# A vision block on one core: the first third of the embedding split by chunk, an early table load, and an earlier pixel request

### Which function is being tuned?

```python
h = patches(x) @ W.T + b + pos                         # [64, 196, 256]
n = layernorm(h)
h = h + softmax(causal(n @ qk @ n.T / 16)) @ n @ ov
n = layernorm(h)
prev = shift_by_one_token(n)
xr, xk = mu_r * n + (1 - mu_r) * prev, mu_k * n + (1 - mu_k) * prev
h = h + sigmoid(xr @ W_r.T) * (relu(xk @ W_k.T) ** 2 @ W_v.T)
```

### What was edited?

ScalarE makes a four-column copy into a spare tile before it waits for any data. The first third of weights and pixels is split by single chunks, on ScalarE, VectorE and TensorE's waits; two new semaphores stand for its first chunk. SyncE asks for pair 1's pixels when the second third of pair 0's has landed, instead of the last.

```diff
+        spare = sb("spare", [TT, 4])
...
+        s_zh0, s_zl0, s_spare = sem("first_chunk_high"), sem("first_chunk_low"), sem("spare_written")
... SyncE
-                sp.wait_ge(s_first[PG - 1], 16)
+                sp.wait_ge(s_first[1], 16)
                 sp.dma_start(pix[1][:], x[1]).then_inc(s_pix[1], 16)
... ScalarE
-                act.wait_ge(s_const, 4)
-                for g in range(PG):
+                act.wait_ge(s_const, 2)
+                copy(spare[:], minus_half[:]).then_inc(s_spare, 1)
+                for c in range(2):
+                    act.wait_ge(s_wp[0], 16)
+                    copy(WpH[:, c, :], raw_p[0][:, c, :]).then_inc(s_wph, 1)
+                    act.wait_ge(s_first[0], 16)
+                    copy(patH[0][:, c, :], pix[0][:, c, :]).then_inc(s_zh0 if c == 0 else s_zh[0], 1)
+                for g in range(1, PG):
                     act.wait_ge(s_wp[g], 16)
                     copy(WpH[:, 2 * g:2 * g + 2, :], raw_p[g]).then_inc(s_wph, 1)
... VectorE
-                for g in range(PG):
+                for c in range(2):
+                    dve.wait_ge(s_wph, c + 1)
+                    low(WpL[:, c, :], raw_p[0][:, c, :], WpH[:, c, :]).then_inc(s_wpl, 1)
+                    dve.wait_ge(s_zh0 if c == 0 else s_zh[0], 1)
+                    low(patL[0][:, c, :], pix[0][:, c, :], patH[0][:, c, :]).then_inc(s_zl0 if c == 0 else s_zl[0], 1)
+                for g in range(1, PG):
                     two = slice(2 * g, 2 * g + 2)
-                    dve.wait_ge(s_wph, g + 1)
+                    dve.wait_ge(s_wph, g + 2)
... TensorE
-                for g in range(PG):
-                    pe.wait_ge(s_wpl, g + 1)
+                for c in range(2):
+                    pe.wait_ge(s_wpl, c + 1)
+                    pe.wait_ge(s_zl0 if c == 0 else s_zl[0], 1)
+                    for m in range(DC):
+                        embed(At(0), m, (c,), ())
+                for g in range(1, PG):
+                    pe.wait_ge(s_wpl, g + 2)
                     for m in range(DC):
                         embed(At(0), m, (2 * g, 2 * g + 1), (g,) if m == 0 else ())
```

### Where does the old version spend its time?

One profiled execution on the slowest core, in us unless ns is written; L12 is line 12 of the kernel. 1 busy time (PEld: TensorE's weight loads), 2 busy tenths in 40 slices (PEclk: granted clock), 3 DMA queues, 4 the chain that ended last, 5 costly groups with the idle time before them and its releaser, 6 DMA issues.

```text
span 803.4 us, 17873 instructions
## 1 busy us (share of the span) xinstructions
PE 788.9 (98%) x5552; PEld 774.3 (96%) x5552; DVE 692.8 (86%) x1789; ACT 572.1 (71%) x1321; POOL 413.3 (51%) x386
## 2 busy tenths in 40 slices
PE   8999999999999999999999999999999999999986
PEld 8899999999999999999999999999999999999976
DVE  4889998898888898888898888998888898888995
ACT  4756767766777766777766677767687767776775
POOL 2232455555565555565545565555554545554574
PEclk9999999999999999999999999999999999999999
DMA  8422333233341323432324331333423324221211
GB/s 285 132 81 81 92 112 56 88 83 108 110 109 39 99 84 110 110 96 50 105 80 110 110 84 56 97 93 110 110 72 68 101 89 110 50 51 12 80 43 60
DMA packets 28298, 72.63 MB, mean 90 GB/s; under 512 B 9712, under 2 KB 15984, under 8 KB 24304
## 3 DMA queue, kind: packets, MB, share of 16 engines
q1 hardware_dynamic: 21776, 34.08, 17.8%
q10 hardware_dynamic: 6496, 38.23, 14.6%
HBM read 59.30 MB, written 12.99 MB: 90 GB/s over the span
## 4 chain that ended last, share of the span: by engine, by line
PE 94%; DVE 3%; POOL 1%; issue 1%; DMA 1%; ACT 0%; DVEq 0%; ACTq 0%
PE psD L1036 14%; PE psD L1037 14%; PE psD L1038 14%; PE psA L1036 11%; PE psA L1037 11%; PE psA L1038 11%; PE psB L1038 4%; PE psB L1036 4%; PE psB L1037 4%; PE psB L1074 3%; PE psC L1157 2%; PE psB L1132 2%; DMA kk<-in_L_tok_W 1%; DVE psC L841 0%; DVE psC L853 0%
## 5 line engine op out<-in xcount | busy, mean ns | idle before, releaser
L1036 PE MATMUL psD<-patH,WpH 128*128 128x392 f32 x384 | 138.3, 360 | 1.6 <-DVE patL L704 1.6
L373 POOL TENSOR_TENSOR kkL<-kk,kkH 128x392 fp32r<-128x392 f32 x62 | 64.5, 1041 | 141.6 <-ACT kkH L430 141.6
L1038 PE MATMUL psD<-patH,WpL 128*128 128x392 f32 x384 | 130.6, 340 | 0.0
L1037 PE MATMUL psD<-patL,WpH 128*128 128x392 f32 x384 | 130.6, 340 | 0.0
L388 POOL TENSOR_TENSOR gate<-gate,h2T 128x392 f32<-128x392 f32 x62 | 80.9, 1307 | 48.6 <-DVE gate L884 48.5
L494 ACT ACTIVATE P<-P,neg_max 98x98 f32<-98x98 f32 (+1 forms) x128 | 52.2, 417 | 54.0 <-DVE patL L704 49.9
L342 POOL TENSOR_TENSOR patL<-pix,patH 128x784 fp32r<-128x784 f32 x32 | 60.6, 1893 | 51.5 <-ACT patH L430 51.5
L373 POOL TENSOR_TENSOR xkL<-xk,xkH 128x392 fp32r<-128x392 f32 x62 | 64.8, 1048 | 40.5 <-ACT xkH L430 40.5
L430 ACT ACTIVATE patH<-pix 128x784 fp32r<-128x784 f32 x96 | 76.3, 858 | 4.3 <-DMA pix<-in_x 4.3
L430 ACT ACTIVATE xnTH<-psB 128x392 fp32r<-128x392 f32 x64 | 31.9, 499 | 64.1 <-DVE psB L769 63.6
L1036 PEld LDWEIGHTS psD<-patH,WpH 128*128 128x128 f32 x384 | 72.2, 188 | 2.4 <-issue 1.7
(11 more groups left out here) (136 smaller groups left out, 2821.5 us busy)
## 6 DMA issues: line engine op xcount, KB each, us to landing
pix<-in_x ACTq DMA_DIRECT2D x30, 1176.0 KB, 6.1
rowY<-lineY SPq DMA_DIRECT2D x31, 392.0 KB, 4.0
out<-gate SPq DMA_DIRECT2D x31, 392.0 KB, 6.1
rowX<-lineX SPq DMA_DIRECT2D x31, 196.0 KB, 3.8
pix<-in_x SPq DMA_DIRECT2D x3, 392.0 KB, 5.0
pix<-in_x SPq DMA_DIRECT2D x1, 1176.0 KB, 5.2
lineX<-rstdX SPq DMA_DIRECT2D x31, 1.5 KB
lineY<-rstdY_shift SPq DMA_DIRECT2D x31, 3.1 KB
```

What stands on the lines that cost most here:

```text
L373: pool.tensor_tensor(o[:, c, :], full[:, c, :], high[:, c, :].bitcast(F32), ALU.subtract).then_inc(s_done, 1)
L1036: pe.matmul(o, lh, rh, start=first, stop=False)
L1037: pe.matmul(o, lh, rl, start=False, stop=False)
L1038: return pe.matmul(o, ll, rh, start=False, stop=last)
```

### How long did it take before?

| | before |
|---|---|
| median of 3 runs | 805.59 us (805.2 to 806.54) |
| the profiled execution's own time | 804.96 us |
| span of the profiled execution | 803.4 us |
| TensorE busy | 788.9 us (98%) |
| VectorE busy | 692.8 us (86%) |
| ScalarE busy | 572.1 us (71%) |
| GpSimd busy | 413.3 us (51%) |
| TensorE's share of the chain of waits | 94% |

### What happened to the run time?

About level: a run takes 0.21% more time than it did.

The changed kernel takes 807.85 us (median of 16 runs, 806.32 to 809.29) against 805.48 us before (median of 16 on the same chip, 805.04 to 806.71): a ratio of 1.0021, 95% interval 1.0013 to 1.0029. It is slower, by 1.70 us in the mean (807.47 against 805.77 us).

A forecast was written before the change was run, and what follows sets the result against it. The prediction took the kernel as bound by TensorE, busy 98% of the span, with only the prologue affected: 805.59 us less 0.1 to 0.4 us gave 805.3 us, between 804.3 and 806.2.

The forecast's parts named there:

- the prologue gives nothing: Prologue: TensorE starts 1.2 us sooner, but the second third stays at 11.36 us; perhaps 0.1 to 0.2 us left as gain.
- the earlier pixels of the second pair: Prologue: pixels come perhaps 1.3 us sooner, but their last third waits behind the weights' centring until 17.73 us; no gain.
- the sum: Whole kernel: 805.59 less 0.1 to 0.4 us, the 0.4 if the later gap shrinks too; about 805.3 us.
- that nothing else changes: Outside the prologue: TensorE is busy 98% of the span, so the change matters only where it idles, in the prologue.

### Why was the prediction wrong?

The forecast was 805.3 us, within 804.3 to 806.2, with a chance of 0.05 for slower by over 0.2%; the changed kernel takes 807.85 us, against 805.48 us before. The forecast took the prologue as the only place where the change acts. The main cause of the loss is elsewhere: the change declares a small tile ahead of the others, and the loop, whose lines it leaves alone, takes 0.93 us longer for that.

**Right: the prologue gives nothing.** It was said that TensorE would start 1.2 us sooner, at 7.8 us where its warm-up transposes end, and then wait for the second third of the embedding, whose start would stay at 11.36 us, because its weights land 6.5 us after their issue whatever ScalarE does. TensorE started at 7.43 instead of 9.01 us, and on the second third at 11.36 us in both kernels; the weights landed 6.5 us after issue in both. The averages of the weights, too, came when they did before (VectorE takes them up at 17.74 against 17.73 us), so the earlier pixels of the second pair bought nothing. Of the 0.1 to 0.4 us that the sum still took off, the two profiled executions show 0.05 us: the first loop step reaches the same product at 116.72 instead of 116.77 us.

**Wrong: that nothing else changes.** The sum had only terms of the prologue. It left out the declaration of a small tile, which moves every tile behind it by 32 bytes. In a loop where TensorE never waits (busy 580.00 of 580 us), 24 steps went from 582.27 to 583.20 us, 0.93 us more. Declaring that tile alone in the kernel before gave the same 583.2 us; all edits with the tile declared last gave 582.27 us. This term is shown in both directions.

**Missing term: time outside the span.** The execution's own time exceeds the span from the first to the last profiled instruction by 1.90 us with the edits and by 1.57 us without, 0.33 us more. The excess stays when the tile is declared last, and three semaphores that nothing uses do not bring it, so it comes with the changed instructions or with their use of the semaphores; with which of them was not tried.

**Missing term: the granted clock.** The forecast saw the idle move from in front of the first third (1.22 us) to in front of the second (1.56 us) and priced it at nothing. In 10 of 16 runs of the changed kernel, and by their times in 7 of 16 before, the clock fell to half for a while. With 806.47 against 805.21 us for the runs without a fall, the mean's 1.70 us splits into 0.93 us of loop, 0.33 us outside the span, and 0.44 us that is left for the runs with falls. Whether the change makes them more frequent is open: 10 of 16 against 7 of 16 may be chance, and with the tile alone, where the prologue is that of the kernel before, it was 5 of 10. Because more than half of its runs had the fall, the median moved by 2.37 us, more than the mean.

That the prologue's idle brings the fall on is supported, not shown. In three traced executions the clock fell to 0.50 close behind an idle of 2.01 to 2.19 us, for about 3.4 us; filling the idle with transposes left 1 such run in 11 where there had been 5. But in one execution of the kernel before with the tiles behind its weights moved, TensorE idled 2.50 us there and kept its clock. The Trainium skill, "TensorE: Matmul & The Clock Gate", section "HAM oscillation — how this bites in real kernels", has idle gaps of TensorE bring its clock down to half; the falls traced here agree with that, each behind an idle of 2.01 to 2.19 us, and the 2.50 us without a fall shows that an idle of that size does not always do it. The length of the idle is not the edit's alone: the forecast had the warm-up transposes end at 7.79 us in every case, but in eight traces they ended between 6.73 and 7.79 us, as the clock rose from its lower level (1.2 GHz) to the upper one (2.4 GHz) between 5.05 and 7.23 us. In the three executions that fell it had risen at 5.77 to 5.95 us; in the filled one at 5.77 us too, and with 1.07 us of idle it stayed. The kernel before, the one with three unused semaphores and the one with the tile alone run the same instructions, and idled 1.22, 1.44 and 2.19 us. So the idle that the forecast read from one execution, and took for fixed, is not the same in the next.

**What stays open: why 32 bytes cost.** The extra time is spread over many products as nanoseconds (the group that reads `xkL` went from 339 to 341 ns, while some others became faster), with no wait and no jump, and repeats from step to step. A shift of 64 bytes cost 0.39 us, and 32 bytes for all but the weights and the small tiles ahead of them 0.52 us, so it is neither a rule of 64-byte boundaries nor one kind of operand. The Trainium skill, "SBUF — State Buffer", section "SBUF: two separate sides", says that TensorE's port never waits on anyone. No row here names a wait, but the products do run at another rate when only addresses differ, and what slows them was not isolated.

### What carries over to other kernels?

Before pricing an edit, list what it changes besides its purpose: a new buffer declared early moves all later ones, and in a loop bound by TensorE that alone was worth 0.93 us in 806, more than the 0.1 to 0.4 us that the edit was to gain. Declare new small tiles last, so that the comparison holds the addresses fixed (nothing here says that the old addresses are the best ones), and lay two traces beside each other product by product, since an even drift shows in no list of waits. An engine that starts sooner gains only up to the next transfer that it cannot move: here 1.58 us of earlier start became 1.56 us of idle one third later. Where times fall into clusters, compare the clusters and the mean as well as the median.

### What did the runs show of the hardware that had not been expected?

- Four layouts of the same loop ran at four rates, steady to about two nanoseconds: two steps took 48.513 us as declared, 48.594 us with all later tiles 32 bytes on, 48.546 us with 64 bytes, and 48.560 us with 32 bytes for the tiles behind the weights only.
- A fall of TensorE's granted clock to 0.50 for about 3.41 us began in one execution 1.32 us after TensorE had resumed work (12.77 us, after an idle that ended at 11.45 us), and in another just before it resumed (9.2 us, the first product at 9.26 us).
- The clock's rise from 1.2 to 2.4 GHz came at another moment in each execution: 28 warm-up transposes that start at 1.96 or 1.97 us in all eight traces took 4.76 us in one and 5.82 us in another, with 213 ns from one to the next before the rise and 109 ns behind it.
- The table load took 1.28 us both when it waited behind the first weights and when it came at 2.30 us; moving it took it off the prologue's path without bringing the second third forward.
